# Reordering one GpSimd step of the window attention and the beat of the two top-2 mixture stages in a four-layer kernel on one core

## The chip, the core and the metric

The kernel runs on one core of a Trainium2 chip. Its engines are TensorE (PE in the rows; its weight loads are PEld), VectorE (DVE), ScalarE (ACT), GpSimd (POOL) and SyncE (SP), which here only issues DMAs. Each engine takes its instructions strictly in the order in which they are written, and they meet only at semaphores. The metric is the device time of one execution in microseconds (us). Three executions of the kernel before took 6571.93, 6574.78 and 6577.69 us, so the median is 6574.78 us.

## What is computed

The model is four pairs of a spatial layer and a token layer with residual sums, on an image batch of 4 x 64 channels x 128 x 128, all in float32. The change touches three of the eight stages: the first (shifted window attention, prefix `wa_`) and the two top-2 mixture-of-experts stages (prefix `t1_` and `t3_`, shown as `t_` in the rows). What these compute, cut to the core:

```python
# stage 1: x = x + window attention of the channel-normalised x
h = _ln_c(x)
qkv = einsum('bchw,oc->bohw', roll(h, (-4, -4)), qkv_w)     # windows of 8 x 8, 4 heads of 16
attn = softmax(q @ k.T * SCALE + bias + mask)
x = x + roll(einsum('bchw,oc->bohw', attn @ v, proj_w) + proj_b, (4, 4))

# stages 4 and 8: t = t + top-2 mixture of 8 experts of the normalised tokens
def _L1_ffn_ref(x, router_w, router_b, expert_w, expert_b):
    router_probs = softmax(x @ router_w + router_b, axis=-1)
    top_p, top_i = top_k(router_probs, 2)
    top_p = top_p / sum(top_p, axis=-1, keepdims=True)
    expert_out = einsum('bnd,edc->bnec', x, expert_w) + expert_b
    gathered = take_along_axis(expert_out, top_i[..., None], axis=2)
    return einsum('bnk,bnkc->bnc', top_p, gathered)
```

## The kernel before

The order on every engine is written out by hand. There is no scheduler.

**Window attention.** The image is taken as two pairs of images, each of 16 strips of 8 rows (`over_strips`), and a strip n as four steps j = 0 to 3 of four windows (`steps`). In the strip's four steps the scores, softmax, values and projection of the strip run, while the normalised input `h` of strip n + 1 is prepared (`mean`, `center`, `square`, `variance`, `log`, `root`, `write_h`) and the result of strip n - 1 is finished. Finishing is `residual` on GpSimd (L320 and L321: `wa_x`, the sum of input and projection, counted by `x1_ready`), then `turn_out` on TensorE (L628, a transpose, half 0 at the end of step 2, half 1 in step 3), then `save_turned` on ScalarE and a store. GpSimd's work in a strip is four `normalise` (L308, the softmax division), one `residual` and one `write_h` (L224, half of the copies of `h`; it waits for `rstd_ready`, the ScalarE exponential at L494). On TensorE the two lines behind `turn_out(n - 1, 0)` are `scores` of step 3 (L579) and the projections `qkv` of the next strip (L563).

**Top-2 mixture.** The tokens are 32 tiles of 2048; a tile has two halves of 1024 tokens. One round per tile is called a beat (`over_beats`): two beats are written out, four times six run in a hardware loop, six are written out. The work of one tile goes through these steps: `stats` (DVE, L1708 to L1714) -> `root` (ACT, L1789, a square root) -> `norm` (DVE, L1720, L1721) -> `normalise` of either half (ACT, L1797, writes `t_h`) -> `turn` (PE, L1888, a transpose into `t_pT`) -> `save_turned` (ACT, L1805, `t_ht`) -> `logits`, `save_logits`, `turn_logits` (PE L1896, ACT L1810, PE L1903) -> `route` (DVE, L1735 to L1741, the two best of eight) -> `gap` (ACT, L1819, an exponential) -> `gate` (DVE, L1745 to L1750, `t_gates`) -> `turn_gates` (PE, L1910) -> `save_gates` (ACT, L1815, `t_gs`) -> DMA to `gate_rows` in DRAM and back, broadcast, into `t_z` (SP, `keep_gates`, `spread_gates`) -> `weigh` (DVE, L1757, eight products of 128 x 1024) -> `mix` of either half (PE, L1920) -> `save_mixed` (ACT, L1824) -> `add_rest` (PE, L1926, L1929) -> `finish` of either half (ACT, L1831) -> `store`. ScalarE must load a table when it passes between the square root and the exponential (the ACT_TABLE_LOAD rows at L1789 and L1819).

Two rules of this chain matter later. `turn(m, 0)` and `turn_gates` write the same PSUM tile `t_pT0`, so `turn(m, 0)` waits until the gates of tile m - 1 have been saved (`gs_saved`, L1886). And `normalise(m, 0)` stands ahead of `save_gates(m - 1)` on ScalarE. In stage 8 the input is joined from two sources by GpSimd (L1685, `join`), the second of them being loaded by SyncE in `load_columns`, two per beat.

Of the kernel before, what the change touches and what calls it, by code (L numbers as in the profile page):

```python
# [109 lines left out]
def stage_window_attention(nc, x, qkv_w, proj_w, proj_b, bias_table, tok):  # L110
# [4 lines left out]
    NSTEP = W // WS // STEP  # L115
# [5 lines left out]
    with ExitStack() as ctx:  # L121
# [165 lines left out]
        @block.gpsimd  # L287
        def _(pool):
            link = Link(pool, pool_done)

            for s, k in ((x1_turned, 1), (yr_ready, 1), (qkv_ready, 1), (scores_ready, 4), (v_saved, 1), (pt_saved, 1),
                         (proj_ready, 1), (scores_read, 1), (h_doubled, 1), (probs_turned, 2), (xt_saved, 2),
                         (pv_ready, NSTEP), (x1_ready, NX), (stored[0], 16), (stored[1], 16)):
                pool.sem_inc(s, k)
            pool.memset(w_rows[:, :, :], 0.0).then_inc(zeros_ready, 1)
            pool.memset(eps[:, :], EPS)
            link(pool.memset(mean_w[:, :], 0.0))
            for g in range(2):
                link(pool.memset(mean_w[64 * g:64 * g + 64, 64 * g:64 * g + 64], 1.0 / C))
            eye(pool, link, ident[:, :])  # L300
            link(pool.iota(iota_q[:, :], pattern=[[0, 1]], base=0, channel_multiplier=1))
            pool.iota(iota_k[:, :], pattern=[[1, 64]], base=0, channel_multiplier=0).then_inc(const_ready, 1)

            def normalise(u, j):
                pool.wait_ge(sum_ready, u + 1)
                p = sc[:, j % 2, :, :, :]
                r = sm[:, j % 2, 1, :, :].unsqueeze(3).to_broadcast([128, STEP, NH, 64])
                pool.tensor_tensor(p, p, r, ALU.mult).then_inc(probs_ready, 1)  # L308

            def write_h(m, par, done):  # L310
                pool.wait_ge(rstd_ready, m + 1)
                pool.wait_ge(qkv_ready, done + 1)
                normalised(pool, par, 1).then_inc(h_doubled, 1)

            def residual(q, k):

                pool.wait_ge(yr_ready, NSTEP * q + NSTEP + 1)
                pool.wait_ge(x1_turned, 2 * q + 1)
                o, p = x1[:, :, :], yr[:, k % 2, :, :]
                pool.tensor_tensor(o[:, :, SHIFT:W], xs[:, k, :, SHIFT:W], p[:, :, 0:W - SHIFT], ALU.add)  # L320
                pool.tensor_tensor(o[:, :, 0:SHIFT], xs[:, k, :, 0:SHIFT], p[:, :, W - SHIFT:W],  # L321
                                   ALU.add).then_inc(x1_ready, 1)

            def begin(bp, n):
                write_h(n, 0, NSTEP * n)

            def strip(bp, i, n, k, first, last):
                def body(s, j, after, back1, back2):
                    if back1:
                        normalise(*back1[0:2])  # L330
                    if j == 2 and not first:
                        residual(n - 1, (k - 1) % NX)
                    if j == 2 and not last:
                        write_h(n + 1, (k + 1) % 2, NSTEP * n)
                steps(n, k, first, last, body)

            def end(bp, n):
                normalise(NSTEP * n - 1, NSTEP - 1)
                residual(n - 1, NX - 1)

            over_strips(pool, begin, strip, end)
# [1134 lines left out]
def stage_top2_ffn(nc, stage, tok, router_w, router_b, expert_w, expert_b, gate_rows, rows=None, image=None):  # L1476
# [8 lines left out]
    NB = B * S // (2 * TILE)  # L1485
# [4 lines left out]
    with ExitStack() as ctx:  # L1490
# [100 lines left out]
        def _(sp):  # L1591
# [15 lines left out]
            def load_columns(t):  # L1607
                since(sp, joined, t)
                for s in range(2):
                    sp.dma_start(xs[H // 2 * s:H // 2 * (s + 1), :, :].rearrange("p t c -> p (t c)"),  # L1610
                                 tokens_of_columns(t)[s]).then_inc(x_in[0], 16)
# [35 lines left out]
            keep_gates(0)  # L1647
            for i in range(2):
                spread_gates(0, i)
                if rows is not None:  # L1650
                    load_columns(7 + i)
            for n in range(NB):
                if rows is None and XR <= n + 4 < NB:
                    load(n + 4)
                if rows is not None and 2 * n + 9 < 2 * NB:
                    load_columns(2 * n + 9)
                if n > 0:
                    store(n - 1)
                if n + 1 < NB:
                    keep_gates(n + 1)  # L1660
                    spread_gates(n + 1, 0)
                if rows is not None and 2 * n + 10 < 2 * NB:
                    load_columns(2 * n + 10)
                if n + 1 < NB:
                    spread_gates(n + 1, 1)
            store(NB - 1)
# [23 lines left out]
        def _(dve):  # L1690
# [25 lines left out]
            def norm(m):  # L1716
                since(dve, h_ready, 2 * m.n - 2)
                s, t = sd[:, m.k % 2, :], nm[:, m.k % 2, :]
                dve.wait_ge(std_ready, m.n + 1)
                link(dve.reciprocal(s, var))  # L1720
                dve.scalar_tensor_tensor(t, total, -0.5, s, ALU.mult, ALU.mult).then_inc(scale_ready, 1)  # L1721
# [31 lines left out]
            def weigh(m, i, pairs):  # L1753
                dve.wait_ge(ht_saved, 4 * m.n + 2 * i + 2)
                for q in pairs:
                    dve.wait_ge(g_in[i][q], 16 * m.n + 16)
                    dve.tensor_tensor(z[:, i, q, :], z[:, i, q, :], ht[:, m.k % HR, i, :], ALU.mult).then_inc(z_ready, 1)  # L1757

            def beat(n):
                weigh(n, 0, [0, 1])  # L1760
                if n.plus(1).within(NB):
                    gate(n.plus(1))
                weigh(n, 0, [2, 3])
                if n.plus(3).within(NB):
                    stats(n.plus(3))
                weigh(n, 1, range(4))
                if n.plus(2).within(NB):
                    route(n.plus(2))
                if n.plus(3).within(NB):
                    norm(n.plus(3))  # L1770

            first = Beat(0, 0, 0)
            for i in range(2):
                stats(first.plus(i))
                norm(first.plus(i))
            stats(first.plus(2))
            route(first)
            norm(first.plus(2))
            gate(first)
            route(first.plus(1))  # L1780
            over_beats(dve, beat, link, 3 + 11 + 1 + 3)

        @block.scalar
        def _(act):
# [49 lines left out]
            def beat(n):  # L1834
                m = n.plus(2)
                due = m.within(NB)
                if due:
                    normalise(m, 0)
                if n.plus(1).within(NB):
                    save_gates(n.plus(1))  # L1840
                if due:
                    normalise(m, 1)
                    save_turned(m, 0)
                save_mixed(n, 0)
                if due:
                    save_turned(m, 1)
                    for i in range(2):
                        save_logits(m, i)
                if n.plus(3).within(NB):
                    root(n.plus(3))  # L1850
                save_mixed(n, 1)
                finish(n, 0)
                if due:
                    gap(m)
                finish(n, 1)
# [11 lines left out]
            root(first)  # L1867
            prepare(first)
            root(first.plus(1))
            root(first.plus(2))  # L1870
            gap(first)
            prepare(first.plus(1), first)
            gap(first.plus(1))
            over_beats(act, beat)

        @block.tensor
        def _(pe):
# [32 lines left out]
                pe.transpose(pT[0][:, 0:128], gates[:, m.k % 2, :, :].rearrange("p e j -> p (e j)"),  # L1910
                             ident[:, :]).then_inc(gates_turned, 1)

            def mix(m, i, gates_of=None):
                since(pe, oc_saved, 2 * m.n + i - 1)
                for q in range(4):
                    if gates_of and q == 2:
                        turn_gates(gates_of, 4 * m.n + 7)
                    pe.wait_ge(z_ready, 8 * m.n + 4 * i + q + 1)
                    for s in range(2):
                        ins = pe.matmul(pO[i][64 * s:64 * s + 64, :], ew[:, q, :], z[:, i, q, 512 * s:512 * s + 512],  # L1920
                                        start=(q == 0), stop=(q == 3))
                    ins.then_inc(mixed, 1)
# [23 lines left out]
            def beat(n):  # L1946
                m = n.plus(2)
                due = m.within(NB)
                mix(n, 0, n.plus(1) if n.plus(1).within(NB) else None)
                if due:  # L1950
                    for i in range(2):
                        turn(m, i)
                    route(m)
                mix(n, 1)
                for i in range(2):
                    add_rest(n, i)
# [879 lines left out]
```

## Time and profile before

| | value |
|---|---|
| median of three executions | 6574.78 us |
| the profiled execution, its own time | 6574.78 us |
| its span | 6572.9 us |
| PE / DVE / ACT / POOL busy | 5202.4 (79%) / 4294.3 (65%) / 3672.9 (56%) / 1270.6 (19%) us |
| window attention | about 0 to 1190 us of the span |
| one strip of it (L320 of two strips at 299.49 and 333.49 us) | 34.0 us |
| first top-2 stage (`t1`) | about 2020 to 2667 us |
| second top-2 stage (`t3`) | about 5807 us to the end |

A row of the timeline gives the start in us, the duration in us, engine, line of the kernel, operation, what is written and read, its shape and how many instructions were merged; in square brackets stands the idle time of the engine before it and what ended it. The profile's summary of granted clock gives TensorE 0.901 of full speed as the mean over the span. Shares of busy time are means over stages with different limits, so the rows below are taken stage by stage.

### The profile page before, as it was taken

How to read it: one execution, taken by the hardware profiler on the slowest of the kernel's cores; microseconds unless marked ns; L12 is line 12 of the kernel's file. 1: busy time of each engine (PE TensorE's matmuls, PEld its weight loads, DVE VectorE, ACT ScalarE, POOL GpSimd, SP SyncE). 2: the span in 40 equal slices, each digit the busy share in tenths (PEclk: the TensorE clock that was granted, in tenths of full speed). 3: DMA queues.
4: the chain of work that ended last, by engine and by line, in shares of the span. 5: the costliest groups of instructions: out<-in, count | busy, mean ns of one | idle time of the engine just before them, and what ended most of it. 6: DMA issues, size and time to landing. Idle time of an engine off the chain costs nothing. (4 is left out here: it accounts for less than half of the span.)

```text
span 6572.9 us, 132203 instructions
## 1 busy us (share of the span) xinstructions
PE 5202.4 (79%) x45758; PEld 3397.8 (52%) x45758; DVE 4294.3 (65%) x9710; ACT 3672.9 (56%) x6942; POOL 1270.6 (19%) x1164
## 2 busy tenths in 40 slices
PE   6886787735996888489978998614999999958887
PEld 4654565313553333279978998201555555523332
DVE  6775777867225889842223344978777777758896
ACT  5665666636445777442234322736676776646665
POOL 3443444124220000420000000032111111121120
PEclk9998999855998999689999999857999999979999
DMA  1111111413335878410000023425666666538777
GB/s 29 33 32 29 27 34 26 130 43 85 88 86 169 281 269 278 135 43 0 0 0 0 7 102 109 105 83 98 82 84 83 82 84 84 72 101 245 232 240 222
DMA packets 794230, 645.98 MB, mean 98 GB/s; under 512 B 496551, under 2 KB 644199, under 8 KB 793779
## 3 DMA queue, kind: packets, MB, share of 16 engines
q1 hardware_dynamic: 792755, 639.06, 39.2%
q8 instruction: 265, 4.34, 0.3%
q14 instruction: 186, 1.52, 0.1%
q0 software_dynamic: 1024, 1.05, 0.1%
HBM read 549.78 MB, written 90.20 MB: 97 GB/s over the span
## 5 line engine op out<-in xcount | busy, mean ns | idle before, releaser
L2343 PE MATMUL sw_pC<-sw_row,sw_wc 128*128 128x128 f32 x10160 | 1158.7, 274 | 56.2 <-DVE sw_row L2218 55.0
L2343 PEld LDWEIGHTS sw_pC<-sw_row,sw_wc 128*128 128x128 f32 x10160 | 1147.4, 191 | 58.2 <-DVE sw_row L2218 55.5
L2777 PE MATMUL sp_pC<-sp_work,sp_bands 64*64 64x512 f32 (+11 forms) x14592 | 985.8, 428 | 43.4 <-issue 43.4
L2206 DVE SCALAR_TENSOR_TENSOR sw_row<-sw_pC,sw_y 128x128 f32<-128x128 f32 x1016 | 337.5, 332 | 791.6 <-PE sw_pC L2343 791.6
L2777 PEld LDWEIGHTS sp_pC<-sp_work,sp_bands 64*64 64x64 f32 x14592 | 600.9, 133 | 431.5 <-issue 364.2
L2716 ACT ACTIVATE sp_pC<-sp_pC,sp_par 128x512 f32<-128x512 f32 x832 | 598.5, 741 | 369.5 <-PE sp_pC L2777 346.8
L1757 DVE TENSOR_TENSOR t_z<-t_z,t_ht 128x1024 f32<-128x1024 f32 x512 | 624.5, 1269 | 76.1 <-DMA t_z<-gate_rows 38.7
L1920 PE MATMUL t_pO<-t_z,t_ew 128*64 128x512 f32 x2048 | 528.8, 634 | 111.1 <-DVE t_z L1757 107.1
L2275 ACT ACTIVATE sw_y<-sw_row 128x128 f32 (+1 forms) x762 | 265.9, 349 | 591.9 <-DVE sw_row L2206 591.9
L2673 DVE TENSOR_TENSOR sp_work<-sp_work,sp_pC 128x512 f32<-128x512 f32 x512 | 351.5, 688 | 168.8 <-ACT sp_pC L2716 168.4
L308 POOL TENSOR_TENSOR wa_sc<-wa_sc,wa_sm 128x1024 f32<-128x1024 f32 x128 | 243.6, 1903 | 563.7 <-DVE wa_sm L404 563.7
L1920 PEld LDWEIGHTS t_pO<-t_z,t_ew 128*64 128x64 f32 x2048 | 124.7, 140 | 370.8 <-DVE t_z L1757 244.0
L2716 ACT ACTIVATE sp_side<-sp_pC,sp_par 64x512 f32<-64x512 f32 x384 | 297.5, 775 | 7.5
L1888 PE MATMUL t_pT<-t_ident,t_h 128*128 128x128 f32 x1024 | 153.5, 296 | 184.6 <-ACT t_h L1797 111.3
L2578 POOL COPY sp_bands<-sp_bands 128x1536 f32<-128x1536 f32 x96 | 141.0, 1468 | 813.7 <-PE sp_pC L2777 777.0
L392 DVE TENSOR_TENSOR wa_sc<-wa_pS,wa_bias 128x1024 f32<-128x1024 f32 (+1 forms) x128 | 147.9, 1155 | 192.1 <-PE wa_pS L579 192.1
L1888 PEld LDWEIGHTS t_pT<-t_ident,t_h 128*128 128x128 f32 x1024 | 118.2, 149 | 257.9 <-issue 126.9
L826 POOL MEMSET c_eps<- 128x1 f32 x2 | 0.2, 102 | 1255.4 <-POOLq L55 1255.4
L1342 DVE TENSOR_TENSOR cb_h<-cb_xs,cb_pY 128x512 f32<-128x512 f32 x64 | 44.0, 688 | 297.0 <-PE cb_pY L1442 282.9
L2790 PE MATMUL sp_pC<-passes,sp_roll 128*128 128x512 f32 x128 | 58.7, 613 | 219.7 <-ACT passes L2707 219.7
L1685 POOL TENSOR_TENSOR passes<-passes,t_xs 128x512 f32 (+1 forms) x64 | 123.8, 1934 | 554.3 <-DMA t_xs<-tokens 554.3
L2671 DVE TENSOR_TENSOR sp_work<-sp_work,sp_pC 64x512 f32<-64x512 f32 x320 | 219.6, 686 | 7.1
(369 smaller groups left out, 10306.1 us busy)
## 6 DMA issues: line engine op xcount, KB each, us to landing
t_z<-gate_rows SPq DMA_DIRECT2D x512, 512.0 KB, 7.5
sp_bands<-windows SPq DMA_DIRECT2D x128, 512.0 KB
c_spent<-tokens SPq DMA_DIRECT2D x128, 256.0 KB, 2.7
cb_xs<-tokens SPq DMA_DIRECT2D x128, 256.0 KB, 2.8
wa_xs<-in_x SPq DMA_DIRECT2D x64, 256.0 KB, 2.8
tokens<-wa_xt SPq DMA_DIRECT2D x128, 128.0 KB, 2.3
tokens<-cb_h SPq DMA_DIRECT2D x64, 256.0 KB, 2.4
t_xs<-tokens SPq DMA_DIRECT2D x32, 512.0 KB, 9.8
```

The source lines that it names most:

```text
L308: pool.tensor_tensor(p, p, r, ALU.mult).then_inc(probs_ready, 1)
L392: dve.tensor_tensor(by_pair[:, :, 0:n, :], pS[:, :, 0:n, :], pairs[0].unsqueeze(2).to_broadcast([128, 2, n, 128]), ALU.add).then_inc(score ...
L1757: dve.tensor_tensor(z[:, i, q, :], z[:, i, q, :], ht[:, m.k % HR, i, :], ALU.mult).then_inc(z_ready, 1)
L1888: ins = pe.transpose(pT[s][:, 128 * j:128 * j + 128], h[:, i, 4 * s + j, :, :].rearrange("p c d -> p (c d)"), ident[:, :])
L1920: ins = pe.matmul(pO[i][64 * s:64 * s + 64, :], ew[:, q, :], z[:, i, q, 512 * s:512 * s + 512], start=(q == 0), stop=(q == 3))
L2206: dve.scalar_tensor_tensor(row[par][c][:, :, PAD:PAD + P2], pC[c][:, 0:2 * P2].rearrange("p (b w) -> p b w", b=2), 0.0, line(sweep, c, i), ...
L2275: act.activation(line(sweep, c, i), row[par][c][:, :, PAD:PAD + P2], ACT.Copy).then_inc(saved[c], 1)
L2343: ins = pe.matmul(pC[c][:, 0:2 * P2], wc[:, sweep, m, :], row[1 - par][c][:, :, m:m + P2], start=(m == 0), stop=(m == 4))
L2671: ins = dve.tensor_tensor(new[halves[here], :], old[halves[here], :], rel[halves[1 - here], :], ALU.add)
L2673: return dve.tensor_tensor(new, old, rel, ALU.add)
L2716: return act.activation(out[rows_out, :], pC[q][rows_in, :], ACT.Relu, bias=par[rows_in, c, BI + i:BI + i + 1], scale=par[rows_in, c, SC + ...
L2777: ins = pe.matmul(out[halves[to], :, low * lo:low * hi], band[halves[k], (NV * g + j) % BANDS, q, AT[k][tap], :], v[halves[k], :, low * at ...
```

## The change

It has three parts, and no instruction is added or removed.

1. In the window attention, `write_h` of strip n + 1 is issued on GpSimd ahead of `residual` of strip n - 1, both in step 2.
2. In the top-2 stages VectorE prepares a tile one beat later than before: `stats` and `norm` are those of tile n + 2 and no longer n + 3, `route` is that of tile n + 1 and no longer n + 2, and the pieces are put between single `weigh` products. TensorE opens its beat with `turn_gates` and `turn(m, 0)`, then mixes half 0, then turns half 1; before it mixed half 0 first, with `turn_gates` between its second and third quarter. ScalarE saves the second mixed half before `root` and no longer after it.
3. In stage 8, SyncE's column loads come one beat later (2n + 7 and 2n + 8 for 2n + 9 and 2n + 10), as the tiles are needed one beat later.

```diff
@@ window attention, gpsimd
+                    if j == 2 and not last:
+                        write_h(n + 1, (k + 1) % 2, NSTEP * n)
                     if j == 2 and not first:
                         residual(n - 1, (k - 1) % NX)
-                    if j == 2 and not last:
-                        write_h(n + 1, (k + 1) % 2, NSTEP * n)
@@ top-2, sync
                 spread_gates(0, i)
-                if rows is not None:
-                    load_columns(7 + i)
...
-                if rows is not None and 2 * n + 9 < 2 * NB:
-                    load_columns(2 * n + 9)
+                if rows is not None and 2 * n + 7 < 2 * NB:
+                    load_columns(2 * n + 7)
...
-                if rows is not None and 2 * n + 10 < 2 * NB:
-                    load_columns(2 * n + 10)
+                if rows is not None and 2 * n + 8 < 2 * NB:
+                    load_columns(2 * n + 8)
@@ top-2, vector
             def beat(n):
-                weigh(n, 0, [0, 1])
-                if n.plus(1).within(NB):
+                stats_due, route_due = n.plus(2).within(NB), n.plus(1).within(NB)
+                if stats_due:
+                    stats(n.plus(2))
+                weigh(n, 0, [0])
+                if route_due:
+                    route(n.plus(1))
+                weigh(n, 0, [1])
+                if stats_due:
+                    norm(n.plus(2))
+                weigh(n, 0, [2])
+                if route_due:
                     gate(n.plus(1))
-                weigh(n, 0, [2, 3])
-                if n.plus(3).within(NB):
-                    stats(n.plus(3))
+                weigh(n, 0, [3])
                 weigh(n, 1, range(4))
-                if n.plus(2).within(NB):
-                    route(n.plus(2))
-                if n.plus(3).within(NB):
-                    norm(n.plus(3))
@@ top-2, scalar
+                save_mixed(n, 1)
                 if n.plus(3).within(NB):
                     root(n.plus(3))
-                save_mixed(n, 1)
                 finish(n, 0)
@@ top-2, tensor
-                mix(n, 0, n.plus(1) if n.plus(1).within(NB) else None)
+                if n.plus(1).within(NB):
+                    turn_gates(n.plus(1), 4 * n.n + 7)
                 if due:
-                    for i in range(2):
-                        turn(m, i)
+                    turn(m, 0)
+                mix(n, 0)
+                if due:
+                    turn(m, 1)
                     route(m)
                 mix(n, 1)
```

GpSimd in the first strips of the window attention; `wa_h` is the normalised input, `wa_x` the finished sum, and a minus marks where a row stood before.

```order
 L308 TENSOR_TENSOR wa_sc<-wa_sc,wa_sm 128x1024
+L311 REGISTER_ALU
+L224 TENSOR_TENSOR wa_h<-wa_xc,wa_sq 128x15x64
+L224 TENSOR_TENSOR wa_h<-wa_xc,wa_sq 128x8x4 x2
 L317 ISA
 L318 ISA
 L320 TENSOR_TENSOR wa_x<-wa_xs,wa_yr 128x8x124
 L321 TENSOR_TENSOR wa_x<-wa_xs,wa_yr 128x8x4
-L311 REGISTER_ALU
-L224 TENSOR_TENSOR wa_h<-wa_xc,wa_sq 128x15x64
-L224 TENSOR_TENSOR wa_h<-wa_xc,wa_sq 128x8x4 x2
```

The finished sum now stands behind the three pieces of `wa_h` on GpSimd.

TensorE in one beat of a top-2 stage before; `t_pO` is the mix, `t_pT` the transposes of tokens and gates, `t_pX` the logits, `t_pY` the result.

```order
L1920 MATMUL t_pO<-t_z,t_ew 64x512 x4
L1910 MATMUL t_pT<-t_ident,t_gates 128x128
L1920 MATMUL t_pO<-t_z,t_ew 64x512 x4
L1888 MATMUL t_pT<-t_ident,t_h 128x128 x16
L1896 MATMUL t_pX<-t_ht,t_rw 32x256 x8
L1903 MATMUL t_pX<-t_ident,t_lc 128x128 x4
L1920 MATMUL t_pO<-t_z,t_ew 64x512 x8
```

The same beat now.

```order
L1909 MATMUL t_pT<-t_ident,t_gates 128x128
L1887 MATMUL t_pT<-t_ident,t_h 128x128 x8
L1917 MATMUL t_pO<-t_z,t_ew 64x512 x8
L1887 MATMUL t_pT<-t_ident,t_h 128x128 x8
L1895 MATMUL t_pX<-t_ht,t_rw 32x256 x8
L1902 MATMUL t_pX<-t_ident,t_lc 128x128 x4
L1917 MATMUL t_pO<-t_z,t_ew 64x512 x8
```

The gates' transpose and the first eight token transposes now stand ahead of the first mix.

ScalarE from the logits to the next tile's normalisation before; `t_oc` is `save_mixed`, `t_mom` is `root`, `t_y` is `finish`, `t_ex` is `gap`, `t_gs` is `save_gates`.

```order
L1810 ACTIVATE t_lc<-t_pX 128x256 x2
L1789 ACT_TABLE_LOAD
L1789 ACTIVATE t_mom<-t_mom,t_eps 128x16
L1824 ACTIVATE t_oc<-t_pO 128x512
L1831 ACTIVATE t_y<-t_pY 128x4x2x64
L1819 ACT_TABLE_LOAD
L1819 ACTIVATE t_ex<-t_ex 128x16
L1831 ACTIVATE t_y<-t_pY 128x4x2x64
L1797 ACTIVATE t_h<-t_xs,t_nm,t_sd 128x126 x8
L1815 ACTIVATE t_gs<-t_pT 128x128
```

The same stretch now.

```order
L1809 ACTIVATE t_lc<-t_pX 128x256 x2
L1823 ACTIVATE t_oc<-t_pO 128x512
L1788 ACT_TABLE_LOAD
L1788 ACTIVATE t_mom<-t_mom,t_eps 128x16
L1830 ACTIVATE t_y<-t_pY 128x4x2x64
L1818 ACT_TABLE_LOAD
L1818 ACTIVATE t_ex<-t_ex 128x16
L1830 ACTIVATE t_y<-t_pY 128x4x2x64
L1796 ACTIVATE t_h<-t_xs,t_nm,t_sd 128x126 x8
L1814 ACTIVATE t_gs<-t_pT 128x128
```

The second `t_oc` now stands ahead of the square root and its table load.

## Rows read from the trace of the kernel before

**Rows 1.** Stretches: us, then busy us and instructions by engine, clock, DMA.

```profile
0.00:1260.00 1260.00, 951.59 (x11737) 670.54 (x11737) 906.44 (x1330) 750.58 (x1289) 477.23 (x322) 0.90 0.14 37
2070.00:2600.00 530.00, 443.39 (x2479) 199.02 (x2475) 477.11 (x1388) 392.02 (x852) 0.00 (x0) 0.99 0.82 276
5875.00:6490.00 615.00, 516.50 (x2480) 203.44 (x2476) 546.60 (x1395) 423.59 (x861) 110.83 (x56) 0.95 0.76 239
```

**Rows 2.** Timeline of strips of the window attention, 299 to 337 us.

```profile
299.49 2.28 POOL L320 TENSOR_TENSOR wa_x<-wa_xs,wa_yr 128x992 f32<-128x992 f32 x1
301.73 0.25 POOL L321 TENSOR_TENSOR wa_x<-wa_xs,wa_yr 128x32 f32<-128x32 f32 x1
...
304.56 4.54 POOL L224 TENSOR_TENSOR wa_h<-wa_xc,wa_sq 128x960 f32<-128x960 f32 x3 [2.57 <-ACT wa_sq L494]
...
307.24 0.60 PE L628 MATMUL wa_pL<-wa_ident,wa_x 128*128 128x128 f32 x4
307.77 1.10 PE L579 MATMUL wa_pS<-wa_ks,wa_qs 32*64 32x128 f32 x32
...
311.18 0.42 DVE L391 TENSOR_TENSOR wa_sc<-wa_pS,wa_bias 128x256 f32<-128x256 f32 x1
...
333.44 1.81 PE L621 MATMUL wa_pL<-wa_sq,wa_mean_w 128*128 128x512 f32 x2 [3.88 <-ACT wa_sq L488]
...
335.18 1.98 PE L579 MATMUL wa_pS<-wa_ks,wa_qs 32*64 32x128 f32 x32
```

**Rows 3.** The stretch from 335 to 337 us, columns as in rows 1.

```profile
335.00:337.00 2.00, 2.00 (x33) 1.58 (x32) 0.00 (x0) 1.70 (x2) 0.99 (x2) 0.50 0.03 8
```

**Rows 4.** Timeline of one beat of the first top-2 stage, 2290 to 2312 us.

```profile
2290.96 0.60 ACT L1831 ACTIVATE t_y<-t_pY 128x512 f32<-128x512 f32 x1 [1.45 <-PE t_pY L1929]
...
2293.12 0.17 DVE L1745 TENSOR_SCALAR t_gt<-t_ex 128x16 f32<-128x16 f32 x1 [0.68 <-ACT t_ex L1819]
...
2293.47 3.16 ACT L1797 ACTIVATE t_h<-t_xs,t_nm,t_sd 128x126 f32<-128x126 f32 x8
...
2296.54 0.26 ACT L1815 ACTIVATE t_gs<-t_pT 128x128 f32<-128x128 f32 x1
...
2297.72 1.09 PE L1888 MATMUL t_pT<-t_ident,t_h 128*128 128x128 f32 x8
...
2300.39 1.14 PE L1888 MATMUL t_pT<-t_ident,t_h 128*128 128x128 f32 x8 [1.58 <-ACT t_ht L1805]
...
2303.42 1.28 ACT L1789 ACT_TABLE_LOAD   x1
...
2303.82 3.65 PE L1920 MATMUL t_pO<-t_z,t_ew 128*64 128x512 f32 x16
...
2304.72 0.31 ACT L1789 ACTIVATE t_mom<-t_mom,t_eps 128x16 f32<-128x16 f32 x1
...
2307.52 0.60 ACT L1824 ACTIVATE t_oc<-t_pO 128x512 f32<-128x512 f32 x1 [2.50 <-PE t_pO L1920]
...
2310.12 1.05 PE L1929 MATMUL t_pY<-t_ident,t_oc 128*128 128x128 f32 x8
...
2311.72 0.17 DVE L1745 TENSOR_SCALAR t_gt<-t_ex 128x16 f32<-128x16 f32 x1 [0.67 <-ACT t_ex L1819]
```

**Rows 5.** Timeline of one beat of the second top-2 stage, 6283 to 6305 us.

```profile
6283.99 1.07 ACT L1831 ACTIVATE passes<-t_pY 128x512 f32 x1
...
6284.86 3.17 ACT L1797 ACTIVATE t_h<-passes,t_nm,t_sd 128x126 f32 x8
...
6295.25 3.65 PE L1920 MATMUL t_pO<-t_z,t_ew 128*64 128x512 f32 x16
...
6304.43 1.03 ACT L1831 ACTIVATE passes<-t_pY 128x512 f32 x1
```

**Rows 6.** Groups by line over the span: busy, mean ns, idle before by releaser.

```profile
L1757 DVE TENSOR_TENSOR t_z<-t_z,t_ht 128x1024 f32<-128x1024 f32 x512 | 624.5, 1269 | 76.1 <-DMA t_z<-gate_rows 38.7 <-issue 35.8
L1745 DVE TENSOR_SCALAR t_gt<-t_ex 128x16 f32<-128x16 f32 x64 | 13.8, 216 | 26.5 <-ACT t_ex L1819 26.4
```

More of the change, by code:

```diff
@@ L1759, in beat @@
             def beat(n):
-                weigh(n, 0, [0, 1])
-                if n.plus(1).within(NB):
+                stats_due, route_due = n.plus(2).within(NB), n.plus(1).within(NB)
[9 more added lines that the diff above has]
+                if route_due:
                     gate(n.plus(1))
-                weigh(n, 0, [2, 3])
-                if n.plus(3).within(NB):
-                    stats(n.plus(3))
+                weigh(n, 0, [3])
                 weigh(n, 1, range(4))
-                if n.plus(2).within(NB):
-                    route(n.plus(2))
-                if n.plus(3).within(NB):
-                    norm(n.plus(3))
             first = Beat(0, 0, 0)
-            for i in range(2):
-                stats(first.plus(i))
-                norm(first.plus(i))
-            stats(first.plus(2))
+            stats(first)
+            norm(first)
+            stats(first.plus(1))
             route(first)
-            norm(first.plus(2))
+            norm(first.plus(1))
             gate(first)
-            route(first.plus(1))
             over_beats(dve, beat, link, 3 + 11 + 1 + 3)
@@ L1869, in _ @@
             root(first.plus(1))
-            root(first.plus(2))
             gap(first)
             prepare(first.plus(1), first)
+            root(first.plus(2))
             gap(first.plus(1))
@@ L1911, in turn_gates, with mix @@
                              ident[:, :]).then_inc(gates_turned, 1)
-            def mix(m, i, gates_of=None):
+            def mix(m, i):
                 since(pe, oc_saved, 2 * m.n + i - 1)
                 for q in range(4):
-                    if gates_of and q == 2:
-                        turn_gates(gates_of, 4 * m.n + 7)
                     pe.wait_ge(z_ready, 8 * m.n + 4 * i + q + 1)
@@ L1948, in beat @@
                 due = m.within(NB)
-                mix(n, 0, n.plus(1) if n.plus(1).within(NB) else None)
+                if n.plus(1).within(NB):
+                    turn_gates(n.plus(1), 4 * n.n + 7)
                 if due:
-                    for i in range(2):
-                        turn(m, i)
+                    turn(m, 0)
+                mix(n, 0)
+                if due:
+                    turn(m, 1)
                     route(m)
```

## The prediction, made before the changed kernel had run

> **What bounds the kernel now.** I read the busy time by stretches first, since the change lies in three stages. In the first top-2 stage VectorE is busy 477.1 of 530 us (90%), TensorE 443.4 (84%), ScalarE 392.0 (74%); in the second it is 546.6 of 615 (89%), 516.5 and 423.6 [rows 1]. VectorE sets the beat there. The timeline of one beat says the same. From one L1745 to the next are 18.60 us, and of these VectorE idles 0.67, for the exponential of the gates [rows 4]. The second stage's beat, from one second `finish` to the next, is 20.44 us [rows 5]. Over both stages VectorE waits 38.7 us for the broadcast gates, 26.4 us for the exponential, and 35.8 us in waits that nothing releases [rows 6].
>
> In the window attention no engine is full: TensorE 951.6 of 1260 us, VectorE 906.4 [rows 1]. A strip is 34.0 us (the table), a chain that passes from engine to engine: in each strip TensorE waits 3.88 us for ScalarE's logarithm, and the scores of step 3 end (307.77 + 1.10) only 2.3 us before VectorE takes them at 311.18 [rows 2]. I read the rest of the strip as lying behind VectorE's softmax steps, so that a delay of VectorE is a delay of the strip.
>
> **Window attention: the moved GpSimd step.** Before, `residual` runs at 299.49, ends near 301.98, and only then does `write_h` begin to wait, 2.57 us, until ScalarE's exponential is done at 304.56. It ends at 304.56 + 4.54 = 309.10 [rows 2]. Put first, `write_h` cannot start earlier, since the exponential releases it, so nothing is gained. GpSimd merely waits 5.1 us where it waited 2.57. `residual` now starts at 309.10 and takes the 2.49 us it took (299.49 to 301.98), to 311.6. Behind `write_h` on GpSimd stand `residual` and the next `normalise`, which begins at about 311.3 now and slips by 0.3.
>
> Who waits for `residual`: TensorE's `turn_out`, L628, at 307.24 [rows 2]. It will stand there until 311.65, 4.4 us. Behind it are `scores` of step 3 (L579, 307.77) and the next projections. The scores would start at 312.2 and end at 313.3; VectorE wants them at 311.18 [rows 2]. So VectorE loses 2.2 us if TensorE keeps its clock. It will not, I think. After the 3.88 us wait, L621 takes 1.81 us and the L579 behind it 1.98 us, against 1.10 us for L579 at 307.77 [rows 2]: the granted clock in that stretch was 0.50, which is 1.2 GHz [rows 3]. The same fall behind a 4.4 us wait makes these scores 0.9 us longer, giving 3.1, and 0.1 for the slower transposes: 3.2 us per strip. Both steps meet in strips 1 to 14 of each pair of images (the first has no `residual`, the last no `write_h`), 28 strips. Term: 28 x 3.2 = 90 us. Bounds: 28 x 2.2 = 62 without the clock, 28 x 4.4 = 123 if the whole wait reaches VectorE; none below 62 that the rows suggest, as every wait that would absorb it lies in the same chain. SyncE's next `xs` load, also released by `residual`, is some 10 us later but has three strips in hand. The later store hangs on nothing.
>
> **Top-2 stages: the new round.** VectorE's own work per beat is unchanged: 18.60 - 0.67 = 17.93 us. What changes is who waits for whom. Now `turn(m, 0)` stands on TensorE ahead of both mixes, it waits for `save_gates`, and that stands on ScalarE behind `normalise(m, 0)`, which stands behind both `finish` and `gap`, and those behind `save_mixed(n, 1)` of the beat before. That closes a ring through TensorE and ScalarE, without slack:
>
> - `turn(m, 0)`: 1.09 (2297.72);
> - mix of half 0: 3.65 and 0.2 to pass to transposes: 3.85;
> - `turn(m, 1)` to the start of the next mix, with saves and logits between: 2303.82 - 2300.39 = 3.43;
> - mix of half 1 to `save_mixed`: 2307.52 - 2303.82 = 3.70;
> - `save_mixed` 0.60, table load and square root 1.30 + 0.31;
> - `finish`, table load, exponential, `finish`, up to `normalise`: 2293.47 - 2290.96 = 2.51;
> - `normalise` to `save_gates`: 2296.54 - 2293.47 = 3.07, and its 0.26 with 0.05 to TensorE.
>
> The sum is 20.1 us, all from [rows 4], against 18.60 now. Before, the gates were turned in the middle of the first mix, from a `gate` at the start of VectorE's beat, and TensorE never stood at `turn` for them. TensorE will now idle 4 us a beat: its last `add_rest` ends 7.3 us after the mix of half 1 starts (2310.12 + 1.05 - 2303.82), and the gates are saved 11.8 us after it (the last four entries and 0.31). In that time it has only the gates' own transpose. VectorE then is the waiting side, some 2.2 us a beat.
>
> A second ring runs through the DMA: gate, save, write to DRAM, broadcast back, `weigh`. Before, two products and the `gate` of the next beat stood near the beat's start, so nearly a whole beat lay between gate and first use. Now only five products (5 x 1.27 us, [rows 6]) and one `stats` lie between them, under 10 us, and the 2.2 of slack. I count it as covered, barely.
>
> First stage: 28 full beats x 1.5 = 42 us. The start is earlier by one tile's `stats`, `route` and `norm`, and the same work comes back in the last beats: 0. Term 42. Bounds: if the ring were not there, 32 x -0.67 = -21; if the DMA ring is late by as much again, 28 x 3 = 84.
>
> Second stage: `finish` takes 1.07 us, and from the mix of half 1 to the second `finish` are 6304.43 - 6295.25 = 9.18 us, then 0.87 to `normalise` (6284.86 - 6283.99) [rows 5]. The ring is 1.09 + 3.85 + 3.43 + 9.18 + 0.87 + 3.07 + 0.31 = 21.8 us, against 20.44: 1.36 x 28 = 38. Three times a burst of eight stores stands ahead of the gates in SyncE's queue, with less slack behind it now. No row prices that. Its bounds are 0 and the 38.7 us that the broadcast now costs [rows 6], if that doubles; I take 4, near the low end, since the beat is longer too. Term 42. The 35.8 us of unreleased waits fall at the loop's boundaries and stay. The later column loads feed `stats` in time: the same distance to it as before, in a longer beat.
>
> ScalarE's exchange of `save_mixed` and `root` is in the ring. It lets `add_rest` start no earlier than it did, for nothing on ScalarE held it before, and puts 1.6 us of `root` on the way to `finish`.
>
> Sum, against the profiled execution's own time, which is the median: 6574.8 + 90 + 42 + 42 = 6749, so 6750 us.
>
> **The rivals.**
>
> *TensorE's clock falls in every beat of the top-2 stages.* For it: the 4 us idle, and the fall behind 3.88 us in [rows 2, 3]. Against: the gates' transpose cuts the idle into two pieces of about 2 us. The fall lasts at least from 333.44 to 335.18 + 1.98, 3.7 us [rows 2], and costs half of that, 1.85, on the ring: 56 x 1.85 = 104, so 6853 us. The Trainium skill ("TensorE: Matmul & The Clock Gate", section "HAM oscillation — how this bites in real kernels") describes exactly this, a loop whose wait in every round lets the clock be throttled in every round. The strip of the trace agrees.
>
> *The attention absorbs its wait.* VectorE would have to find 2 to 3 us elsewhere in the strip. Against it, its unbroken run from the scores on; for it, that TensorE is idle a quarter of the stage. Only the top-2 stages pay: 6574.8 + 84 = 6659 us.
>
> *Faster.* VectorE stays the bound of the top-2 stages: single `weigh` products between the steps hide the exponential and the broadcast, and 26.4 + 38.7 = 65 us [rows 6] go, with the attention unchanged: 6510 us. This decides from the point at which the ring is under 17.9 us; it would need some step of my ring, such as `normalise`, to be off it by 2.2 us. Against it: each piece is ordered by an engine's own sequence or by a semaphore that I can name.
>
> *It cancels.* The top-2 stages gain 65, the attention loses 62: 6572 us.
>
> **How the numbers follow.** The forecast 6750 gets 0.60, the clock rival 0.20, the absorbed wait 0.11, faster 0.06, cancelling 0.03. The forecast's own bounds are 6700 to 6800. To hold 8 in 10 the range takes in most of the absorbed wait and of the clock rival: 6655 to 6865 us. A difference under 0.2% (13 us) can't be told from none. Faster by more than that 0.06, within it 0.03, slower 0.91.
>
> **What would show it.** In the attention: L628 with a wait of about 4.4 us for `wa_x` from GpSimd in 28 strips, a strip of 37.2 us, and `write_h` starting no earlier after the exponential. In the top-2 stages: a beat of 20.1 and 21.8 us; TensorE's token transposes waiting for ScalarE's gates; VectorE's waits spread over `norm`, `gate` and `route`, and its busy share down to about 85%. The prediction is wrong if L628 does not wait, if the beat stays at 18.6, or if VectorE waits mainly for the broadcast, which would make the DMA ring the bound.

## The result, and the profile of the changed kernel

The changed kernel takes 6849.03 us (median of 4 runs, 6845.38 to 6851.96), the kernel before 6576.23 in the same rounds: a ratio of 1.0416, with a 95% interval of 1.0397 to 1.0433. Forecast were 175 us more, measured are 273. The time lies inside the stated range (6655 to 6865), near its upper end. The sign is the forecast's; the size is that of its first rival, the clock that falls in every beat (6853). The execution that left the profile took 6859.88 us.

The attention. The timeline of the changed kernel shows part of a strip; the columns are those of [rows 2].

```profile
322.77 2.05 PE L621 MATMUL wa_pL<-wa_sq,wa_mean_w 128*128 128x512 f32 x2 [3.88 <-ACT wa_sq L488]
...
327.99 4.54 POOL L224 TENSOR_TENSOR wa_h<-wa_xc,wa_sq 128x960 f32<-128x960 f32 x3 [5.12 <-ACT wa_sq L494]
...
332.49 2.33 POOL L320 TENSOR_TENSOR wa_x<-wa_xs,wa_yr 128x992 f32<-128x992 f32 x1
...
335.08 1.12 PE L628 MATMUL wa_pL<-wa_ident,wa_x 128*128 128x128 f32 x4 [3.52 <-POOL wa_x L321]
336.13 1.98 PE L579 MATMUL wa_pS<-wa_ks,wa_qs 32*64 32x128 f32 x32
...
338.26 0.42 DVE L391 TENSOR_TENSOR wa_sc<-wa_pS,wa_bias 128x256 f32<-128x256 f32 x1 [3.57 <-PE wa_pS L579]
```

GpSimd waits 5.12 us for the exponential where it waited 2.57 [rows 2], and `residual` (L320) comes behind `write_h` (L224). TensorE stands 3.52 us at `turn_out` (L628), where 4.4 were forecast, and the scores behind it take 1.98 us, not 1.10. VectorE waits 3.57 us. The strips around it are 37.7 to 37.8 us, forecast 37.2. The table of waits says how often: engine, what waited, for whom, us in total, times, longest.

```profile
PE t_pT L1909 <- DVE t_gates L1748: 157.8, 61, 13.1
PE t_pT L1887 <- ACT t_gs L1814: 153.6, 60, 8.9
PE wa_pL L628 <- POOL wa_x L321: 109.5, 32, 4.6
...
DVE t_z L1755 <- DMA t_z<-gate_rows: 160.2, 59, 13.4
...
DVE wa_sc L391 <- PE wa_pS L579: 96.6, 29, 3.6
...
DVE t_gt L1743 <- ACT t_ex L1818: 38.9, 56, 1.6
```

The first two rows are the top-2 stages: TensorE now waits for the gates, and after their transpose again for ScalarE's copy of them. One beat of the first stage:

```profile
2400.74 4.88 PE L1917 MATMUL t_pO<-t_z,t_ew 128*64 128x512 f32 x16
...
2405.55 1.09 PE L1887 MATMUL t_pT<-t_ident,t_h 128*128 128x128 f32 x8
...
2408.89 3.65 PE L1917 MATMUL t_pO<-t_z,t_ew 128*64 128x512 f32 x16
...
2414.72 0.58 ACT L1830 ACTIVATE t_y<-t_pY 128x512 f32<-128x512 f32 x1
...
2417.20 3.16 ACT L1796 ACTIVATE t_h<-t_xs,t_nm,t_sd 128x126 f32<-128x126 f32 x8
...
2418.32 0.32 PE L1909 MATMUL t_pT<-t_ident,t_gates 128*128 128x128 f32 x1 [2.08 <-DVE t_gates L1748]
2420.27 0.25 ACT L1814 ACTIVATE t_gs<-t_pT 128x128 f32<-128x128 f32 x1
...
2420.66 1.94 PE L1887 MATMUL t_pT<-t_ident,t_h 128*128 128x128 f32 x8 [2.02 <-ACT t_gs L1814]
```

The beat, from one `mix` of half 0 (2400.74) to the next (2422.53), is 21.8 us. The other even beats of this stage are 21.1 to 22.7 us (forecast 20.1), those of the second stage about 23.9 (forecast 21.8). The two waits are there, 2.08 and 2.02 us with 0.32 us of work between them. Behind them TensorE runs at its lower level: the eight transposes take 1.94 us and not 1.09, and the mix of half 0 4.88 and not 3.65. By the windows (columns as in rows 1), one stretch from each top-2 stage of the length of [rows 1]:

```profile
2140.00:2670.00 530.00, 391.75 (x2021) 187.12 (x2019) 399.29 (x1168) 333.96 (x724) 0.00 (x0) 0.86 0.69 227
6080.00:6695.00 615.00, 476.72 (x2176) 207.09 (x2175) 494.68 (x1225) 379.56 (x760) 95.42 (x49) 0.84 0.70 213
```

VectorE is down from 90% busy to 75% in the first and from 89% to 80% in the second (forecast about 85%), and the granted clock from 0.99 and 0.95 to 0.86 and 0.84. Who waits for whom has turned round, as the groups by line show:

```profile
L1755 DVE TENSOR_TENSOR t_z<-t_z,t_ht 128x1024 f32<-128x1024 f32 x512 | 644.7, 1300 | 163.5 <-DMA t_z<-gate_rows 160.2 <-ACT t_ht L1804 2.3
L1917 PE MATMUL t_pO<-t_z,t_ew 128*64 128x512 f32 x2048 | 554.3, 690 | 3.2 <-DVE t_z L1755 3.1
```

VectorE waits four times as long for the broadcast as in [rows 6]; with the 35.8 us there that nothing released, which these rows no longer have, its idle time before the products has doubled (163.5 for 76.1). Yet TensorE's mix waits 3.1 us in all for VectorE's products. What TensorE does wait for from VectorE are the gates, and these stand behind the products on VectorE. But in 56 beats `gate` itself (L1743) still waits for ScalarE's exponential when the products are done, as the last row of the waits above says. So in the even beats the broadcast is late for VectorE and late for nobody else: it hangs in the slack that the ring leaves. In the three beats of the second stage with the burst of stores it is not so. VectorE waits about 12 us there, and the beats take 32.0, 32.2 and 31.9 us. The first of them:

```profile
6282.11 1.23 DVE L1755 TENSOR_TENSOR t_z<-t_z,t_ht 128x1024 f32<-128x1024 f32 x1 [12.02 <-DMA t_z<-gate_rows]
```

### The profile page after: what moved, and what is told of

Same layout as the page of the kernel before. It is cut to its first block and busy times, and to the rows that moved or that the text cites. A ratio compares the mean times of both kernels' runs of the same rounds, so it can differ in the third digit from the quotient of the medians.

```text
span 6858.1 us, 132327 instructions
## 1 busy us (share of the span) xinstructions
PE 5320.3 (78%) x45758; PEld 3504.9 (51%) x45758; DVE 4319.6 (63%) x9710; ACT 3684.3 (54%) x6946; POOL 1269.2 (19%) x1164
## 5 line engine op out<-in xcount | busy, mean ns | idle before, releaser
L1755 DVE TENSOR_TENSOR t_z<-t_z,t_ht 128x1024 f32<-128x1024 f32 x512 | 644.7, 1300 | 163.5 <-DMA t_z<-gate_rows 160.2
L1917 PE MATMUL t_pO<-t_z,t_ew 128*64 128x512 f32 x2048 | 554.3, 690 | 3.2 <-DVE t_z L1755 3.1
L1887 PE MATMUL t_pT<-t_ident,t_h 128*128 128x128 f32 x1024 | 194.5, 352 | 257.8 <-ACT t_gs L1814 153.6
L1823 ACT ACTIVATE t_oc<-t_pO 128x512 f32<-128x512 f32 x128 | 76.6, 599 | 459.1 <-PE t_pO L1917 459.1
L1917 PEld LDWEIGHTS t_pO<-t_z,t_ew 128*64 128x64 f32 x2048 | 156.1, 160 | 322.5 <-issue 282.9
L1887 PEld LDWEIGHTS t_pT<-t_ident,t_h 128*128 128x128 f32 x1024 | 154.9, 182 | 319.4 <-issue 259.1
```

The lines of the kernel that those rows point to most:

```text
L1887: ins = pe.transpose(pT[s][:, 128 * j:128 * j + 128], h[:, i, 4 * s + j, :, :].rearrange("p c d -> p (c d)"), ident[:, :])
```

## The experiments

The kernel before was run beside each, and took 6572 to 6574 us. Where two kernels are set against each other the medians are used.

**Does the loss add up from its parts?** The two parts were run alone: `e1_attention_only` swaps the two GpSimd calls, `e2_top2_only` has all the rest of the change.

> The kernel before with the attention's part of the change alone (write_h ahead of residual on GpSimd). Theory of the prediction (TensorE stands at the transpose of the finished sum, VectorE gets its scores late, TensorE's clock falls behind the wait): the attention ends 1290 instead of 1182 us in the changed kernel's trace, so 6576 + 105 = 6681 us. Rival (the attention absorbs it and the top-2 stages carry the whole loss): 6576 to 6590 us. Rival (the two parts act on each other): neither, and e1 and e2 don't add up to +273.

6684.12 us, ratio 1.0168 (1.0151 to 1.0185): 111 us more, where the forecast has 90.

> The kernel before with the top-2 stages' part of the change alone. Theory (ring through TensorE and ScalarE, and a clock that falls in every beat): 6849 - 105 = 6744 us, beats of 21.4 and 23.8 us as in the changed kernel. Without additivity anything else.

6741.93 us, ratio 1.0259 (1.0242 to 1.0276): 169 us more, where it has 84. 111 + 169 = 280 against 273 for the whole: the parts add up within 7 us.

**Which engine's order costs the top-2 part its time?** Two kernels split it.

```diff
 e3_old_tensor_beat: e2 with TensorE's beat of the kernel before
...
-                if n.plus(1).within(NB):
-                    turn_gates(n.plus(1), 4 * n.n + 7)
-                if due:
-                    turn(m, 0)
-                mix(n, 0)
+                mix(n, 0, n.plus(1) if n.plus(1).within(NB) else None)
                 if due:
-                    turn(m, 1)
+                    for i in range(2):
+                        turn(m, i)
```

> e2 with TensorE's beat as before (half 0 is mixed first, the gates turned between its second and third quarter); VectorE, ScalarE and SyncE as changed. Theory of the ring: the mix of half 0 (3.85 us) leaves the ring, which falls from 20.1 to 16.3 us, under VectorE's 17.9; TensorE no longer idles 4 us and keeps its clock; beat 18 to 19 us in the first stage, total 6560 to 6620 us. Rival (the ring through the DMA, or VectorE's new order itself, is what bounds the changed kernel): beat stays at 20 us or more and the total above 6680 us.

6607.83 us, ratio 1.0055 (1.0038 to 1.0072): 35 us of the 169 are left. The cut part of the edit gives `mix` its `turn_gates` back.

> The kernel before with nothing but TensorE's new beat (gates and first half's turn ahead of the first mix). Theory of the ring: the ring is there without the square root (20.1 - 1.6 = 18.5 us) and TensorE waits in it, so its clock can fall: beat 18.6 without a fall, 20 to 20.5 with it; total 6640 to 6680 us. Rival (it is VectorE's later preparation that costs, TensorE's order is harmless): 6576 us, within 10.

6727.90 us (two executions), ratio 1.0235 (1.0215 to 1.0256): TensorE's order alone, with every other engine as before, makes 155 of the 169 us. (155 and the 35 of `e3` are more than 169: the two orders' costs overlap.) Its timeline:

```profile
2320.19 0.60 ACT L1831 ACTIVATE t_y<-t_pY 128x512 f32<-128x512 f32 x1 [1.45 <-PE t_pY L1927]
...
2323.82 0.33 PE L1910 MATMUL t_pT<-t_ident,t_gates 128*128 128x128 f32 x1 [2.03 <-DVE t_gates L1750]
...
2326.16 1.57 PE L1888 MATMUL t_pT<-t_ident,t_h 128*128 128x128 f32 x8 [2.02 <-ACT t_gs L1815]
2327.66 4.79 PE L1918 MATMUL t_pO<-t_z,t_ew 128*64 128x512 f32 x16
```

The same two waits and the same slow mix. My expectation was 50 to 90 us too low, since it took `root` out of the ring here; the first row shows why that is wrong. Where ScalarE does not have `root` at that place, it stands 1.45 us idle there until TensorE's `add_rest` is done.

What `e3` still loses has another cause. VectorE's order puts gate and first use closer, and in its timeline VectorE waits for the broadcast in many beats, 35 times in all:

```profile
2288.47 1.23 DVE L1755 TENSOR_TENSOR t_z<-t_z,t_ht 128x1024 f32<-128x1024 f32 x1 [0.90 <-DMA t_z<-gate_rows]
...
2306.89 1.22 DVE L1755 TENSOR_TENSOR t_z<-t_z,t_ht 128x1024 f32<-128x1024 f32 x1 [0.81 <-DMA t_z<-gate_rows]
```

The waits add up to 110.5 us, against 38.7 before [rows 6]; all idle time before these products is 117.3 us, against 76.1. The three beats with the burst of stores are 31.9, 33.4 and 31.9 us. But TensorE's granted clock is lower too, in the stretches of [rows 1] 0.93 and 0.91 where it was 0.99 and 0.95:

```profile
2070.00:2600.00 530.00, 440.91 (x2370) 202.73 (x2371) 455.38 (x1327) 376.74 (x824) 0.00 (x0) 0.93 0.80 267
5875.00:6490.00 615.00, 501.31 (x2384) 207.45 (x2383) 553.82 (x1357) 413.48 (x833) 106.73 (x54) 0.91 0.75 234
```

How the 35 us divide between the broadcast and the clock no run shows.

**Is `root` in the ring?** `e6_root_first` is `e2` with ScalarE's `root` back ahead of `save_mixed`; `e8_vector_order_only` is `e3` with the same line moved back.

> The top-2 part of the change with one line back: ScalarE takes the square root and its table load (1.6 us) ahead of save_mixed again, not between save_mixed and the first finish. The prediction's working put that root into the ring, between mix and finish: by it 56 beats become 1.6 us shorter, and the time 6742 - 90 = 6652. The rival, that the first finish waits for TensorE's add_rest in any case (5.76 us from mix to finish where ScalarE does not have the root there, 5.83 where it has): 6735 to 6745.

6741.43 us, ratio 1.0258 (1.0238 to 1.0279): within 1 us of `e2`.

> The kernel before with the new order on VectorE and SyncE of the top-2 part alone; TensorE and ScalarE keep their old order. Without ScalarE's moved root it tells what of the 35 us of the kernel with TensorE's old order is due to the root. If the transfers of the gate rows bound that kernel (VectorE waits 0.8 to 0.9 us for them in a beat and up to 13 us at the loop's edges), the root changes nothing: 6600 to 6612. The rival, that the root delays save_mixed's followers and with them the transfers' start: 6560 to 6590.

6602.85 us, ratio 1.0049 (1.0031 to 1.0067), against 6607.83. In neither place can an effect of `root` be told.

**What is the clock's share?** If TensorE works on something in the two waits, the clock should stay, and the waits themselves remain.

```diff
 e5_fill_top2: e2 with idle products; fill writes columns of pT that nobody reads
...
                 if n.plus(1).within(NB):
+                    pe.wait_ge(ht_saved, 4 * n.n + 8)
+                    fill(1, 8)
                     turn_gates(n.plus(1), 4 * n.n + 7)
+                    fill(1, 8)
```

> The top-2 part of the change (both orders of the beat, attention as before), with eight products of the identity with itself ahead of the turning of the gates and eight behind it in every beat, so that TensorE is not idle for the whole of the two pieces of 2 us. They write columns of a pT buffer that nobody reads, and change no result. The theory: the clock falls because of those two idle pieces, and that is 1.74 us of the beat (turning 1.87 instead of 1.09, mix of half 0 4.81 instead of 3.85). Then the clock stays up, the t1 beat goes from 21.6 to about 20 us, and the time from the 6742 of the same kernel without them to about 6645 (56 beats by 1.74 is 97 us). The rival, that the clock has another reason and that its price is not in the ring: 6735 or more, since the products stand in the same wait and add up to 1 us to a beat.

6649.35 us, ratio 1.0120 (1.0100 to 1.0140): 93 us less than `e2`.

```profile
2417.77 1.84 PE L1907 MATMUL t_pT<-t_ident 128*128 128x128 f32 x15
...
2419.91 0.33 PE L1913 MATMUL t_pT<-t_ident,t_gates 128*128 128x128 f32 x1 [0.30 <-DVE t_gates L1748]
2420.07 1.95 PE L1907 MATMUL t_pT<-t_ident 128*128 128x128 f32 x16
...
2422.25 1.06 PE L1887 MATMUL t_pT<-t_ident,t_h 128*128 128x128 f32 x8 [0.23 <-ACT t_gs L1814]
2423.24 3.65 PE L1921 MATMUL t_pO<-t_z,t_ew 128*64 128x512 f32 x16
```

Transposes and mix are back at 1.06 and 3.65 us; the beat is 19.7 us, and 21.5 in the second stage. Nothing else was changed: the gates' copy is made 11.4 us after the start of the mix of half 1, in this kernel as in the changed one. This is the direct test of the rival, and it holds. Where the loop turns the clock still falls (mix of half 0 4.7 to 5.1 us), so 93 us is the price in the other beats.

`e10_half_fill_top2` has the fill behind the gates' transpose alone.

> The top-2 part with eight such products behind the turning of the gates alone, none ahead of it. TensorE's beat then still has one idle piece of 2 us, ahead of the gates' turning, and none behind. If one idle piece of 2 us is not enough to bring the clock down, this gives the same as with both filled, 6640 to 6655. The rival, that the clock is down after the first piece already: 6700 to 6745.

6669.99 us, ratio 1.0149 (1.0133 to 1.0164): neither of the two. Its beats in the first stage are 19.7 or 20.9 us, in changing order. Two neighbours:

```profile
2424.61 0.34 PE L1913 MATMUL t_pT<-t_ident,t_gates 128*128 128x128 f32 x1 [2.08 <-DVE t_gates L1748]
2424.77 3.58 PE L1907 MATMUL t_pT<-t_ident 128*128 128x128 f32 x16
...
2445.51 0.33 PE L1913 MATMUL t_pT<-t_ident,t_gates 128*128 128x128 f32 x1 [2.08 <-DVE t_gates L1748]
2445.68 1.95 PE L1907 MATMUL t_pT<-t_ident 128*128 128x128 f32 x16
```

After the same wait of 2.08 us the clock is down in one beat and up in the next. Where it is down, the fill itself runs slowly and holds up the transposes. One idle piece thus brings it down in some beats only.

The attention was treated the same way: `e7_fill_attention` is `e1` with fourteen idle products ahead of `turn_out(n - 1, 0)`.

> The attention part of the change alone, with fourteen products of the identity with itself ahead of the turning of x1, into the buffer that the turning writes afterwards, so no result changes. The strip is 37.75 us with the change and 34.1 without. Of the 3.65 us more, the theory puts some 0.9 on the clock that falls in TensorE's wait of 3.5 us (the four turnings at 1.12 us and the scores at 1.98 instead of about 1.04) and the rest on the wait itself. Then the strip is about 36.8 us, and the time 6684 - 28 x 0.9 = about 6659. The rival, that the whole 3.65 is the wait and the clock only lies beside it: 6680 to 6690.

6646.06 us, ratio 1.0109 (1.0090 to 1.0129): 38 us less than `e1`, 13 more than expected.

```profile
326.14 0.63 PE L628 MATMUL wa_pL<-wa_ident,wa_x 128*128 128x128 f32 x4
...
326.70 1.10 PE L579 MATMUL wa_pS<-wa_ks,wa_qs 32*64 32x128 f32 x32
...
327.95 0.42 DVE L391 TENSOR_TENSOR wa_sc<-wa_pS,wa_bias 128x256 f32<-128x256 f32 x1 [2.25 <-PE wa_pS L579]
```

From the transposes to VectorE's row are 1.81 us, against 3.18 in the changed kernel (335.08 to 338.26). That is 1.37 us a strip for the clock: 0.88 in the scores and 0.49 in the transposes.

`e11_after_filled` is the whole changed kernel with both fills.

> The changed kernel whole, with both sets of idle products (top-2 and attention). If the two prices of the clock are apart from one another, they add up: 93 us less for the top-2 part (6742 to 6649) and 38 less for the attention (6684 to 6646), so 6849 - 131 = about 6718. What stays above the kernel before, some 145 us, is the two waits themselves: about 73 in the attention and 75 in the top-2 stages, against 90 and 84 in the prediction's sum. The rival, that the two fills do not add up: over 6740.

6721.63 us, ratio 1.0224 (1.0208 to 1.0239), as expected within 4 us. The prices of the clock add up.

**Does the same trick help the kernel before?** In it TensorE has the wait of 3.88 us [rows 2], with L621 and L579 slow behind it. `e9_before_filled` fills that wait.

```diff
 the kernel before, with products that nobody reads
                     if j == 1 and not last:
+                        pe.wait_ge(scores_read, s + 2)
+                        for c in range(14):
+                            pe.matmul(pS[:, c % 2, c // 2 % 2, :], ident[:, :], ident[:, :], start=True, stop=True)
                         variance(n + 1, 1)
```

> The kernel before, with nothing of the change, and fourteen products of the identity with itself in the attention strip, into pS once the scores there have been read, ahead of the second variance product; nobody reads them and no result changes. In the kernel before TensorE waits 3.88 us there, and behind that wait its clock is down: the variance product L621 takes 2.05 us and the scores behind it 1.99, against about 1.02 and 1.04 at full clock. If that clock is in the strip's chain, as the clock is in the chain of the changed kernel, the strip gets 1.5 to 2 us shorter, and 30 strips give 45 to 60 us: 6515 to 6530. The rival, that the strip of the kernel before is set by another engine: 6570 to 6580, and TensorE's rows are short all the same.

6560.80 us, ratio 0.9984 (0.9975 to 0.9993): faster, but by 11 us and not 45 to 60.

```profile
324.90 3.29 PE L663 MATMUL wa_pS<-wa_ident 128*128 128x128 f32 x28
...
328.94 1.10 PE L621 MATMUL wa_pL<-wa_sq,wa_mean_w 128*128 128x512 f32 x2 [0.76 <-ACT wa_sq L488]
...
329.97 1.10 PE L579 MATMUL wa_pS<-wa_ks,wa_qs 32*64 32x128 f32 x32
...
333.21 4.53 POOL L224 TENSOR_TENSOR wa_h<-wa_xc,wa_sq 128x960 f32<-128x960 f32 x3 [1.72 <-ACT wa_sq L494]
...
333.73 2.78 DVE L397 TENSOR_TENSOR wa_sc<-wa_sc,wa_mx 128x1024 f32<-128x1024 f32 x1
...
337.95 1.13 PE L563 MATMUL wa_pQK<-wa_h,wa_w_cols 128*128 128x256 f32 x4 [1.20 <-DVE wa_h L224]
...
346.01 0.45 PE L579 MATMUL wa_pS<-wa_ks,wa_qs 32*64 32x128 f32 x8 [2.53 <-issue]
...
348.87 1.56 PE L579 MATMUL wa_pS<-wa_ks,wa_qs 32*64 32x128 f32 x24 [2.42 <-issue]
```

The clock is up in both rows, and that saves 1.6 us. The strip gets only 1.0 us shorter, 33.1 for 34.1. The reason that the rows suggest is L397, which lies inside GpSimd's `write_h` (L224) in both kernels. It takes 2.78 us here and 2.00 in the kernel before, where `write_h` starts at 304.56 [rows 2]; outside `write_h` it takes 1.23. Its row in the kernel before:

```profile
305.86 2.00 DVE L397 TENSOR_TENSOR wa_sc<-wa_sc,wa_mx 128x1024 f32<-128x1024 f32 x1
```

In both it ends 3.30 us after `write_h` starts (336.51 - 333.21 and 307.86 - 304.56): L397 starts earlier, but ends no earlier against `write_h`. And `write_h` waits for ScalarE's exponential, which gains from the 0.7 us of L621 but not from the 0.9 of L579. The projections then wait for VectorE's share of `wa_h`, 1.20 us for 0.42. The Trainium skill ("GPSIMD Engine Reference", section "1. Specifications") says that GpSimd shares its path to SBUF with VectorE, in contention with VectorE's instructions that have two SBUF inputs. L397 is one, and by that row the trace agrees. The second loss is at the turn of the loop, in four strips of the stage. A second wait of 2.0 to 2.6 us that nothing releases comes there, where the kernel before has one of 2.3 to 2.8 us and at two of the turns a short second one, 0.4 and 0.9. These strips are 37.6 to 39.3 us instead of 35.6 to 37.4.

`e12_before_filled_wide` has three products of 512 columns in place of the fourteen, six instructions for 28.

> The kernel before with the same fill in the attention's 3.88 us wait, but as three products of 512 columns (six instructions) in place of fourteen of 128 (28 instructions); again nobody reads them. The kernel with fourteen has strips of 33.1 us against 34.1, but each fourth one, where the loop turns, is 38 to 39 us against 37, with a second wait of 2.42 us that nothing releases on TensorE ahead of the scores. If that second wait comes from the number of instructions in the loop's body, six instructions do not bring it: each fourth strip is then 36 to 37 us and the time goes from 6561 to 6540 to 6550. The rival, that the wait at the loop's turn has nothing to do with the count of instructions: 6556 to 6566, as before.

6562.22 us, ratio 0.9981 (0.9972 to 0.9990), the same as `e9`. The strips are 33.1 us, and those at the turns 37.3 to 38.7. The second wait is still there, shorter, with 0.8 to 1.7 us. So fewer instructions shorten it, but do not take it away and do not change the time; what it is stays open. Both kernels are 10 us faster than the kernel before.

## Why the prediction was right in sign and wrong in size

The runs split the loss as follows; each price of a wait is that of the kernel with its fill, less 6573.

| term | forecast | runs |
|---|---|---|
| attention, the wait | 62 | 6646 - 6573 = 73 |
| attention, the clock | 28 | 6684 - 6646 = 38 |
| top-2, the ring, bursts and loop turns | 84 | 6649 - 6573 = 76 |
| top-2, the clock | 0 | 6742 - 6649 = 93 |
| sum | 174 | 280 (the whole: 273) |

- *The attention's chain held, instruction by instruction.* `write_h` starts no earlier, `residual` is pushed behind it, L628 waits, VectorE waits. L628 waits 3.52 us and not 4.4, but VectorE's loss without the clock was read within 0.4 us of a strip (73 / 28 = 2.6, forecast 2.2). The clock's part was mis-sized: I had 0.1 us for the slower transposes, and they cost 0.49.
- *The top-2 ring held.* It was worked out as 20.1 and 21.8 us at full clock; the kernel with the clock held has 19.7 and 21.5. By these beats it costs 28 x (1.1 + 1.06) = 60 us, of which the second stage's part is rough, as its beats before were uneven (mostly 19.5 to 23 us by VectorE's L1745). The other 16 of the 76 fall outside the even beats, and the runs do not split them exactly: where the loop turns (26.8, 27.8 and 27.5 us in the first stage, for 24.6, 23.5 and 24.1 before), in the first two beats (25.3 and 20.5 us for 20.2 and 18.7), and in the beats with the burst (31.8, 32.0 and 31.7 us), for which I had 4.
- *One entry of the ring was wrong.* "ScalarE's exchange of `save_mixed` and `root` is in the ring" fell with `e6`. The row that says so stood in [rows 4]: the first `finish` comes after 1.45 us of idle time for TensorE's `add_rest`. The exchange fills that hole with 1.6 us of `root`. The length of the ring came out nearly right because 1.61 for `root` had been put where 1.45 of waiting belongs.
- *The failed step is the sentence "the gates' transpose cuts the idle into two pieces of about 2 us"*, the argument on which the clock rival got 0.20. The two pieces are as forecast (2.08 and 2.02), but 0.32 us of work between them did not hold the clock. The clock on the ring is a term of 93 us that the forecast's sum put at nothing. The rival's price, 104 us from [rows 2], was close to it. That its total, 6853, lies 4 us from the measured time is luck in part: the attention was 21 us too low in it, the ring 8 and the clock 11 too high, and the parts add up to 7 more than the whole. The Trainium skill's rule on a loop whose wait in each round throttles the clock in each round ("TensorE: Matmul & The Clock Gate", section "HAM oscillation — how this bites in real kernels") is what happened, and the trace agrees: 1.5 to 1.9 us for 1.09, and 4.2 to 5.8 for 3.65, in beat after beat of both stages.
- *The DMA ring, "covered, barely", was so in the even beats.* The criterion that I gave for it was bad: VectorE does wait mainly for the broadcast, 160.2 us, and yet the broadcast is not the bound there, since TensorE's mix waits 3.1 us in all and `gate` waits for ScalarE behind it. In the three beats with the burst it was not covered (12 us of waiting, beats of 32 us). With TensorE's old order `e3` and `e8` lose 35 and 29 us, in which the broadcast and a lower clock are not parted.
- *Faster, absorbed and cancelling* are excluded: no engine found 2 us elsewhere, and the ring is above 17.9 us.

## What to carry to other kernels

An instruction put ahead of others on an in-order engine costs its own wait plus what the wait does to the engine's clock, and on TensorE the second can be the larger one: ask after each new wait how the work behind it runs, and do not count on a single short instruction inside the wait to save it. A few products that nobody reads tell the two apart in one run. Before you add an instruction to a chain, look whether that engine stands idle at that place anyway; and judge whether a late transfer is the bound by who waits for its reader, and for what stands behind the reader on the same engine, not by how long the reader waits.

## What the runs showed of the hardware that was not expected

- TensorE's clock fell to its lower level in every beat of the top-2 stages, in the beat shown behind two idle pieces of 2.08 and 2.02 us with 0.32 us of transpose between. With the second piece filled, the first alone brought it down in some beats and not in others, behind equal waits of 2.08 us.
- A VectorE product of 1.23 us took 2.00 us beside GpSimd's `write_h` in the kernel before, and 2.78 in the filled one, where it started earlier; in both it ended 3.30 us after `write_h` started. A strip whose TensorE part got 1.6 us faster was only 1.0 us shorter.
- At the turn of the attention's loop, longer by six instructions of TensorE in each strip, a second wait came that nothing releases, 0.8 to 1.7 us there and 2.0 to 2.6 with 28 instructions. Its cause was not found.
